# A two-FFN-and-attention block on one core: the order of work taken from a stored table of urgencies instead of a search of 600 random schedules

**Profiler page.** The page is one execution under the profiler, slowest core; times in us unless marked ns, Lnnn a source line. Parts: engine busy times, 40 slices in busy tenths (PEclk is TensorE's granted clock), DMA queues, the critical chain, the costliest instruction groups (busy, mean ns, idle before and its releaser), DMA issues.

```text
span 536.7 us, 9735 instructions
## 1 busy us (share of the span) xinstructions
PE 473.3 (88%) x2975; PEld 387.2 (72%) x2975; DVE 348.2 (65%) x1064; ACT 270.9 (50%) x612; POOL 282.8 (53%) x290
## 2 busy tenths in 40 slices
PE   8896889879989998999979899899999999798961
PEld 4785767767777787878868778777767877676851
DVE  5995884223566587799976789874887643344432
ACT  5861324545565554776554345485445555455520
POOL 4167273554565456540465557666555646455553
PEclk9998998998998999999998999999999999999997
DMA  8961222243421233320012322212444244344332
GB/s 245 379 214 50 59 89 75 79 134 103 123 78 52 90 102 100 94 54 21 31 61 77 91 56 63 66 60 76 105 116 122 93 120 128 90 135 116 93 91 68
DMA packets 74353, 53.68 MB, mean 100 GB/s; under 512 B 9664, under 2 KB 68928, under 8 KB 74304
## 3 DMA queue, kind: packets, MB, share of 16 engines
q1 hardware_dynamic: 66112, 36.26, 23.0%
q0 software_dynamic: 8192, 16.79, 10.3%
HBM read 26.87 MB, written 26.15 MB: 99 GB/s over the span
## 4 chain that ended last, share of the span: by engine, by line
PE 30%; DVE 9%; issue 5%; another core or an unknown queue 2%; ACT 2%; DMA 1%; POOL 1%; POOLq 0%; DVEq 0%; ACTq 0%
PE pool L885 8%; PE pool L874 4%; PE gu L842 3%; PE gu L840 3%; PE gu L841 3%; DVE X L1243 2%; PE pool L823 1%; PE pool L897 1%; DMA yg<-y_sorted,places 1%; PE gu L799 1%; POOL yg L1177 1%; PE gu L801 1%; PE gu L800 1%; DVE hs L1220 1%
## 5 line engine op out<-in xcount | busy, mean ns | idle before, releaser
L1156 POOL DMA_INDIRECT x_sorted<-xn,places x128 | 128.5, 1004 | 114.2 <-PE gu L842 39.6
L1177 POOL DMA_INDIRECT yg<-y_sorted,places x128 | 124.8, 975 | 97.3 <-PE gu L842 38.5
L885 PEld LDWEIGHTS pool<-w,hT 128*128 128x128 f32 x708 | 88.2, 193 | 48.4 <-issue 46.5
L885 PE MATMUL pool<-w,hT 128*128 x708 | 101.7, 287 | 22.7 <-ACT hT L1036 12.1
L1220 DVE TENSOR_TENSOR hs<-gs,gu 128x512 f32<-128x512 f32 x92 | 61.0, 665 | 90.7 <-ACT gs L1030 61.9
L1030 ACT ACTIVATE gs<-gu 128x512 f32<-128x512 f32 x124 | 72.1, 584 | 75.9 <-PE gu L801 30.1
L840 PE MATMUL gu<-w,xbt_hi 128*128 x177 | 83.6, 472 | 1.0 <-DVE hs L1224 0.5
L1011 ACT ACTIVATE ys<-pool 128x256 f32<-128x256 f32 x92 | 34.3, 375 | 87.6 <-PE pool L885 56.4
L841 PE MATMUL gu<-w,xbt_lo 128*128 x177 | 70.6, 399 | 0.0
L1036 ACT ACTIVATE hT<-pool 128x512 f32<-128x512 f32 x92 | 53.2, 579 | 34.4 <-PE pool L874 20.6
L842 PE MATMUL gu<-w,xbt_hi 128*128 x177 | 70.5, 398 | 0.0
(11 more groups left out here) (132 smaller groups left out, 797.3 us busy)
## 6 DMA issues: line engine op xcount, KB each, us to landing
xb<-x_sorted SPq DMA_DIRECT2D x85, 128.0 KB
y_sorted<-ys SPq DMA_DIRECT2D x85, 128.0 KB
x_sorted<-yg SPq DMA_DIRECT2D x6, 512.0 KB, 6.5
X<-x_dram SPq DMA_DIRECT2D x8, 256.0 KB, 4.6
x_sorted<-xn,places POOLq DMA_INDIRECT x128
yg<-y_sorted,places POOLq DMA_INDIRECT x128
out_dram<-X SPq DMA_DIRECT2D x8, 256.0 KB
raw<-gate_w_dram SPq DMA_DIRECT2D x4, 256.0 KB, 4.8
```

The lines of the kernel that those rows point to most:

```text
L885: mm = pe.matmul(dst[:, j * D:(j + 1) * D], hT[r % 2][:, at:at + P], w_flat[:, bass.ds(expert[r][j] + 2 * GU + half * D, D)], start=half = ...
L1156: nc.gpsimd.indirect_dma_start(x_sorted[l, g], bass.IndirectOffsetOnAxis(places[l, g][:, k, t:t + 1], 0), xn[:, b, t % T], None).then_inc( ...
L1177: nc.gpsimd.indirect_dma_start(yg[slot][:, k, t], None, y_sorted[l, g], bass.IndirectOffsetOnAxis(places[l, g][:, k, at:at + 1], 0)).then_ ...
```

**Old kernel.**

| what | value |
|---|---|
| median of three runs (lowest, highest) | 536.97 us (533.19, 540.45) |
| profiled execution, its span | 538.52 us, 536.7 us |
| mean granted clock of TensorE in it | 0.975 |
| TensorE multiply busy | 473.3 us (88%) |
| VectorE / GpSimd / ScalarE busy | 348.2 / 282.8 / 270.9 us |
| 128 scatters, mean of one | 128.5 us, 1004 ns |
| 128 gathers, mean of one | 124.8 us, 975 ns |
| 92 `hT_copy` of a pair, mean of one | 53.2 us, 579 ns |
| `down`, 708 matmuls: busy, idle before them | 101.7 us, 22.7 us |

**Computes.**

```python
def _L0_ffn_ref(x, ...):                 # E_ROUTED = 8, TOP_K = 2, I = 256, h = 128
    shared = jnp.einsum('bsi,hi->bsh', silu(x @ shared_gate.T) * (x @ shared_up.T), shared_down)
    probs = jax.nn.sigmoid(jnp.einsum('bsh,eh->bse', x, router_w) + routing_bias)
    scores, indices = jax.lax.top_k(probs, TOP_K)
    scores = scores / jnp.sum(scores, axis=-1, keepdims=True)
    w = zeros((t, E_ROUTED)).at[arange(t)[:, None], idx].add(sc)
    g = silu(jnp.einsum('th,ehi->tei', xf, gate_w)); u = jnp.einsum('th,ehi->tei', xf, up_w)
    return shared + jnp.einsum('tei,eih,te->th', g * u, down_w, w).reshape(b, s, h)

x = x + 0.5 * ffn(layernorm(x))          # layer 1 of the kernel
x = x + attn(layernorm(x))               # layer 2: rope, kv = k^T v, num / den, conv over v, gate, Wo
x = x + 0.5 * ffn(layernorm(x))          # layer 3
```

**Patch.** The partition into groups, the pieces, the tiles and the instructions of each piece are the same. Layer and group become one number in all names and semaphores of the routing. The search goes; each family of pieces gets its shift from one letter of a stored text, in steps of 0.1, so the lists of all engines differ. The hand-over behind a piece of TensorE is 20 instead of 16, behind one of another engine 14 instead of 16, and behind `hT_copy` 11 more, for the address of the expert's weights (one unit of the plan is 10 ns). These numbers act on the order alone.

```diff
-GROUPS = {1: ((0, 2), (2, 5), (5, 8)), 3: ((0, 2), (2, 5), (5, 7), (7, 8))}
+GROUPS = (((1,0),(1,1),),((1,2),(1,3),(1,4),),((1,5),(1,6),(1,7),),((3,0),(3,1),),((3,2),(3,3),(3,4),),((3,5),(3,6),),((3,7),),)
-PACE, HOP, NEAR = 160, 16, 10
+PACE, HOP, NEAR = 160, 14, 10
+HOP_PE, ADDRESS = 20, 11
-ROUNDS, SEED = 600, 1
+LETTERS = "".join(chr(c) for c in range(35, 126) if c not in (39, 92))
+URGENCY = (
+    "HPP]OPc}]ZPIXXhGLHQLbTiP^FACPHNFN?K>Ea<F7]9-NB`HTdKP@.D>IZdGReJF=QH8H@XB;VOgWQ_ZP%JIXPTQgPRRPI`SS9HWOa##5Y`f7O"
...
-        op(("hT_copy", r), "ACT", 50, ("hidden_turn", r), back("down", 2))
+        op(("hT_copy", r), "ACT", 48, ("hidden_turn", r), back("down", 2), lands=ADDRESS)
...
+    def hop(self, key):
+
+        return HOP_PE if self.ops[key][0] == "PE" else HOP
+
...
     def search(self):
 
-
         serial = {key: n for n, key in enumerate(self.ops)}
-        plain = {key: (self.urgency(key), self.stage(key), serial[key]) for key, o in self.ops.items() if o[0]}
-        family = {key: self.family(key) for key in plain}
-        families = sorted(set(family.values()), key=str)
-        rng = np.random.default_rng(SEED)
-        best, shift = None, {}
-        for n in range(ROUNDS):
-            trial = dict(shift)
-            if n:
-                for i in rng.integers(len(families), size=rng.choice((1, 3, 10, 40))):
-                    trial[families[i]] = rng.normal(0, 1.2) if rng.random() < 0.8 else 0
-            rank = {key: (u + trial.get(family[key], 0), *more) for key, (u, *more) in plain.items()}
-            if self.schedule(rank) and (best is None or max(self.end.values()) <= best[0]):
-                best, shift = (max(self.end.values()), rank), trial
-        self.schedule(best[1])
+        families = list(dict.fromkeys(self.family(key) for key, o in self.ops.items() if o[0]))
+        shift = {f: (LETTERS.index(c) - 44) / 10 for f, c in zip(families, URGENCY, strict=True)}
+        self.schedule({key: (self.urgency(key) + shift[self.family(key)], self.stage(key), serial[key])
+                       for key, o in self.ops.items() if o[0]})
...
-                t = max(t, end[n] + (o[3] + HOP if o[0] != engine else 6))
+                t = max(t, end[n] + (o[3] + self.hop(n) if o[0] != engine else 6))
...
         def after(key):
 
-            return end[key] + ops[key][3] + HOP if key in end else None
+            return end[key] + ops[key][3] + self.hop(key) if key in end else None
```

More of the change, by code:

```diff
@@ L31 @@
 NA = 5
-GROUPS = {1: ((0, 2), (2, 5), (5, 8)), 3: ((0, 2), (2, 5), (5, 7), (7, 8))}
-NG = {l: len(GROUPS[l]) for l in (1, 3)}
-GROUP_LIST = [(l, g) for l in (1, 3) for g in range(NG[l])]
+GROUPS = (((1,0),(1,1),),((1,2),(1,3),(1,4),),((1,5),(1,6),(1,7),),((3,0),(3,1),),((3,2),(3,3),(3,4),),((3,5),(3,6),),((3,7),),)
+NG = len(GROUPS)
 XT, XB, HB, YB, GB, YG, ROOMS, POOL = 6, 5, 4, 3, 3, 3, 2, 4
-PACE, HOP, NEAR = 160, 16, 10
+PACE, HOP, NEAR = 160, 14, 10
+HOP_PE, ADDRESS = 20, 11
 LOADED, COLD = 4, 340
@@ L39 @@
 WARM = 20
-ROUNDS, SEED = 600, 1
-BLANK = 2 * T * D
[L44 to L63, removed]
+LETTERS = "".join(chr(c) for c in range(35, 126) if c not in (39, 92))
+URGENCY = (
+    "HPP]OPc}]ZPIXXhGLHQLbTiP^FACPHNFN?K>Ea<F7]9-NB`HTdKP@.D>IZdGReJF=QH8H@XB;VOgWQ_ZP%JIXPTQgPRRPI`SS9HWOa##5Y`f7O"
+    "T`]I?ZPPq}L176PTWA=[GZW1P>OJVc8BEZHf=hlkQKkPNTRgFYt?XNCOMK?QGTXHMKSZC8T+][HMUP_9M6d;_ETWNcPKKPUGYKFX9P^USWDT_["
+    "FAQcFPQXO`_fULJAZPRbeRXTsLSFOCTX#RNTXWRi^P<JD<IfBTXPQT>PL(a#SORKKPKrBCDIIP[W[[BFOS:8UARVwE[_X.?ZSOTFMG]F2SRPQ7"
+    "@Vi>QIXIQNWVbMKKX_;PPJJMN2TI0[F:WMNm5bQU;IWNWV_POcNDKNEPP[[>G[Y`6iCB#.PO2qHeD;YUMMSNPAK:}PdANP$Pl$ZI]lC5Pcc^jP"
+    "E8VE9RTKA1H@JE8]U}NPPWCe[[DDoF[k[_M}Qg;QIXKKgK.MFNVbv@OKUO@RV:PzzcXaSU^dQTM[JI=HyXG`lQR^MMG8w`JN#=F^t]7QNAWPR["
+    "JP+KL,HPb0NgFR8F`T`TRYlvHNEqN6QFCVMZINQiEJJFD809NH58BQnEQK_^LXI;UO=QFEdTPD8.^>bKwWZ^IUE`gEYZXNYB}`QZQCWeL?figu"
+    "n}cxDh[k{oPGSisZthkoRXa;DVE9L|4SZcsR?FZ9PR`:^a.MWb<maUAYXNX=(kHNNG3PVNHLR9ZMETT/L@NZ_T;WS4lQYHn_^F9(H^NBm[ec=m"
+    "PTtbf{FWGTI>IFUMLAhPB:NIiBLGNETRfCQE:hLNYMFUEfEPJSj1^M57DjSKkO[5PSFU<TDJDfyPTTaBPXLPSTR]#PNdD`XPIrX]PR[PWRYRNB"
+    "My]ZLjl[a]`QId3XofA?bVO]Nan;TMaBbUP&LRy6RQa4InMMMRy<DNW]3YJM=^rLReUPGVML4iVPqqPtOLWSLPik]OPiPYyaBSZ[aRKJ`SYLPM"
+    "sQGiUIVPbAON@MVbb9^USOPIZapUWNJEPl6YMhH]Q:X@ES`PIUPUrKXTiPnMeRok]A:mTHkS3BaGV`PXX[JI[TFWbaJd^NbMdRaPHSJ}4`GQVW"
+    "NfwNSPHXIdWYCnPbZM[XRvQZXXPPVPKP@>_MYcSdOOfVPaP?BRgQPJKJ9}qIT`ZLeb?_PVH<POLSaTPP7lQKPMOYxZAKYhh3LPRNTDP3M^bqI["
+    "CEBKUX4OScPFJDTPTPNP]qIAhAWQMEX3_]4HOoCJsRPLLfjD?ZSWLUHYYFX;]IPMP1S<PSn=SNS][,N@HMfNHPaPQ<C#nPeFTBObM^OP^T`F[N"
+    "dTTB;PMSa^BHF_QmPOKP]`P`A_[:b.Rt^FYGYVUJHCP}e#ZNZSVPk@JRD_peEq=U?JCmPeN[;_e5Ge;=v_;]WCiHVl>I`%:_7U>7NOPTQG[LIW"
+    "P#Kc5S}O:VK[Pk8O-kFb:oZZaSQZGRP}TJ{f|q]Yu7PnNRR`Po>JeNP]VT[QRB?M9TPLcKHeCN6UH^PNaD%VT)BJFPO>UXJP0PmLUCYGZaJeNo"
+    "Y@YPSTGPMPIFJGNWCP7OPG[DUH(JcL>hOLKCRGEPT=WPAbIONPqeKA6OCKFSBMCJY(IKdAN/KQF*PV=)K_=MGKZDPHFM]FJvUKMZOPS<Y;IbY;"
+    "<MeXNR9W7LP%RHHQaB5UFPOYPNHL_O1OPNTC;OmZCL:QOSU6wAJ}Oq,QQ8[NhZESAA@KaMr>iL[gDYB8PTS<hNS>xBPVK`Ibq}SSkLb.GSJV6^"
+    "PQnLb#R;-QeFKg}OH1>QISP`+NMd#*KP[?QKh$@}IB]6ZOUW_JVhL]=IwPLHgVLdOW-O]`E9ULNicRBCM@RZ.@gJ>Xs4PXSd]KBBEWE-IY)z:U"
+    "HLSKYD>IOZ]PPP@F*IGP8YZMCQFT^LAUG>Vf)PX<CWJF-XQWNPUaRFbUXaTK")
@@ L64, with blocks, pairs, width @@
+BLANK = 2 * T * D
+def blocks(g):
+    return 2 * T * len(GROUPS[g]) + E - 1
+def pairs(g):
+    return (blocks(g) + 1) // 2
+def width(g, n):
+    return min(2, blocks(g) - 2 * n)
+def tiles(g):
+    return T * len(GROUPS[g])
+ROOM = max(blocks(g) for g in range(NG)) * P
 LOADS = ([(("x", 0), 256, 1), (("squares",), 128, 1), (("router",), 4, 1), (("x", 1), 256, 1), (("tables",), 52, 1),
@@ L70, in group_of @@
 def group_of(l, b):
-    return next(g for g, (first, end) in enumerate(GROUPS[l]) if first <= b < end)
+    return next(g for g, members in enumerate(GROUPS) if (l, b) in members)
 class Plan:
@@ L81, in __init__ @@
         self.pair, self.first_pair = [], {}
-        for lg in GROUP_LIST:
-            self.first_pair[lg] = len(self.pair)
-            self.pair += [(*lg, n) for n in range(pairs(*lg))]
+        for g in range(NG):
+            self.first_pair[g] = len(self.pair)
+            self.pair += [(g, n) for n in range(pairs(g))]
         self.describe()
@@ L123, in describe @@
             op(("out", b), "SP", 47, *(("add", 3, b, s) for s in ("first", "second", "shared")))
[L124 to L128, removed]
+        for g in range(NG):
+            self.route(g)
+            self.experts(g)
+        for r, (g, n) in enumerate(self.pair):
+            self.routed(r, g, n)
     def norm(self, l, b, *needs):
@@ L140, in norm @@
             g = group_of(1, b)
-            free += tuple(("scatter", 1, g, n) for n in range(2 * tiles(1, g)))
+            free += tuple(("scatter", g, n) for n in range(2 * tiles(g)))
         op(("norm", l, b, 0), "ACT", 80, ("shift", l, b), *free)
@@ L169, in gated, with route @@
         self.op(("hid", u), "DVE", 60, ("silu", u))
-    def route(self, i, l, g):
+    def route(self, g):
         op = self.op
[L173 to L191, removed]
@@ new lines, in route @@
+        logits = [("bias", *member) for member in GROUPS[g]]
+        if g >= 2:
+            for key in logits:
+                e, length, needs, lands = self.ops[key]
+                self.ops[key] = (e, length, needs + [("probs", g - 2)], lands)
+        op(("clamp", g), "DVE", 32, *logits, ("weigh", g - 1) if g else None)
+        op(("sigmoid", g), "ACT", 31, ("clamp", g))
+        op(("inverse", g), "DVE", 47, ("clamp", g))
+        op(("probs", g), "DVE", 92, ("inverse", g), ("sigmoid", g))
@@ L192, in route @@
+        op(("best", g), "DVE", 116, ("probs", g))
+        op(("second", g), "DVE", 142, ("best", g))
+        op(("choose", g), "DVE", 13, ("second", g))
+        op(("count", g), "PE", 35, ("choose", g), ("cut_earlier",))
+        op(("based", g), "DVE", 106, ("count", g), ("table", g - 1) if g else None, ("place", g - 1) if g else None)
+        op(("place", g), "DVE", 74, ("based", g))
+        op(("table", g), "DVE", 85, ("based", g))
+        op(("weigh", g), "DVE", 53, ("second", g))
         free = ()
-        if i < ROOMS:
-            free = (("blank", i),)
-        else:
-            other = GROUP_LIST[i - ROOMS]
-            free = (("pair_turn", self.first_pair[other] + pairs(*other) - 1),)
@@ L198, in route @@
[L198 to L202, removed]
+        if g < ROOMS:
+            free = (("blank", g),)
+        else:
+            other = g - ROOMS
+            free = (("pair_turn", self.first_pair[other] + pairs(other) - 1),)
+        for n in range(2 * tiles(g)):
+            op(("scatter", g, n), "POOL", 126, ("place", g), *free, ("norm", *GROUPS[g][n // 2 // T], 1), lands=200)
+            free = (("scatter", g, n),)
@@ L203, in experts @@
+    def experts(self, g):
         op = self.op
-        done = [("store", self.first_pair[l, g] + n) for n in range(pairs(l, g))]
```

(135 more changed lines are left out.)

86 lines of the change are left out of this document (43 added, 43 removed).

**Forecast.** TensorE was taken to bound the kernel, leaving 63.7 us idle to move; 6.7 (second product's wait), 1.3 (rest of the middle), 2 (54 to 121 us) and 2 (end) make 12 us: 537.0 - 12 = 525.0 us, range 512 to 537.

**Effect.** Run time went down by 6.3%.

| | before | after |
|---|---|---|
| median (lowest, highest) | 537.0 us (533.19, 540.45) | 503.65 us (499.58, 507.42) |
| after / before, 95% interval | | 0.9367 [0.9326, 0.9408] |
| profiled execution, its span | 538.52 us, 536.7 us | 507.38 us, 505.2 us |
| TensorE busy, idle (span less busy) | 473.3, 63.4 us | 468.1, 37.1 us |
| mean granted clock | 0.975 | 0.983 |

A forecast was written before the change was run, and what follows sets the result against it.

The forecast's parts named there:

- The bound: Whole kernel: TensorE bounds it, 473.3 of 537 us being multiplies, so only its 63.7 us of doing nothing can move.
- the sum's choice of a cause: Middle 389 us: largest part with one cause is the routed pair's second product waiting, 13.4 us; half filled, 6.7 us.
- the one wait that the new hand-overs describe: Second product of a routed pair: 8.5 us for the copied hidden rows, 4.9 us for its own issue; 6.7 us gained.
- everything else that another order could do: Gains outside that wait: 1.3 us in the middle, 2 us between 54 and 121 us, 2 us at the end.
- between 54 and 121 us: Where first groups wait for routing and scatters: 2 of TensorE's 10.3 us idle gained.
- The first 54 us: Start of the kernel: bound by loads at DMA share 0.68, so its time stays.
- The end: Behind 510 us: 2 us gained; last store, eight gathers and landing stay, more shared-expert units may be left for it.
- Busy time: TensorE over the whole kernel: instructions stay the same, so its 473.3 us of multiplies cannot move.
- The forecast way to a slower kernel: Six group borders: late scatters or gathers, 1 us each, two per border, cost 12 us, giving 549; slower by over 2% 0.08.

**Why the forecast had the right sign and less than half of the size.**

**The main cause of the measured 33 us is the more thorough search for the order, not the longer planned hand-overs.** Four lists of work from 600 random sets (the kernel before, two more seeds, and one with the new hand-overs) took 533.7 to 543.5 us. Four lists from a table searched ahead of the build (the stored one, and three from searches of some 940,000 sets) took 502.6 to 520.8 us, two of them with the old hand-overs, one of these at 502.6 us against 503.7 us of the full change. The two sets do not touch. In the short searches TensorE idles 61 to 67 us, in the long ones 36 to 46 us, and its work is the same 2975 multiplies. What the table's own search looked like is not known; that a long one gives the time with the old hand-overs is what is shown. The long search also took worse sets on its way, which the old loop never does; how much is due to the number of sets and how much to this was not separated.

**Some of the 33 us is the luck of two lists.** The four short lists average 538.0 us, the four long ones 509.4: 28.6 us. The plan, which is what a search shortens, ends at 493.0 to 504.2 us for the short lists and at 474.8 to 477.5 us for the long ones. The change itself moved its plan by 15.5 us (493.0 to 477.5) and the kernel by 33: the chip takes 44 us more than the plan with the list of before and 26 us more with the stored one. Over all eight lists this loss is 26 to 50 us; the stored list loses least of all. Why one list loses more than another is not shown.

**The bound was named rightly.** TensorE was busy 473.3 of 536.7 us, and 26.4 of the 31.5 us that the profiled span lost are idle time of TensorE, at all places: 4.2 us up to 54 us, 4.8 us up to 121, 11.1 us up to the end of the last routed pair, 6.3 us behind it. (In the 40 slices of the profile before, four of those from the third to the 38th read 6 or 7 tenths, the others 8 and 9.)

**The step that failed is the sum's choice of a cause.** It took the one wait that the new hand-overs describe, 13.4 us between 121 and 510 us at the second product of a routed pair, gave back half of it, and left only 5.3 us for everything else that another order could do. The search had no term. Set against the sum's own terms, 8.0 us were forecast between 121 us and the last routed pair (6.7 for this wait, 1.3 for the rest) and 11.1 came; between 54 and 121 us 2 were forecast and 4.8 came; behind the last pair 2 and 6.3; in the first 54 us none and 4.2; of TensorE's busy time none and 5.2. So most of what the sum missed lay outside the stretch of this wait. Measured, this wait fell by 9.3 us (13.4 to 4.1; over the whole kernel 22.7 to 5.7), more than forecast; but that is not where the time is decided. With 600 sets and the new hand-overs it fell to 13.7 us, yet TensorE idled 67.2 us in the profiled execution against 63.4 before, and the kernel took 533.7 us. A long search with the old hand-overs left 13.6 us of it and idled 36.3 us; it won 11.3 us between 121 us and the last routed pair (29.2 to 17.9) with 10.4 us of this wait still there. So that the middle came near its forecast 8.0 us was luck as to the cause. With the old list kept and only this product moved one place back, the wait fell by 11.0 us, the turn of the next pair's hidden rows waited 4.5 us more, and 529.5 us were left: TensorE's idle time fell by 4.5 us, under half of what the wait's row promises.

**What the hand-overs add in time stays open.** From the turn of a pair's hidden rows to its second product they plan 0.11 us more (16 + 50 + 16 units became 20 + 48 + 11 + 14). They do lower this wait: 5.4 and 5.7 us against 13.6 and 14.5 us in long searches. The long lists with them took 503.7 and 510.5 us, without them 502.6 and 520.8 us; the means, 507.1 and 511.7 us, differ by less than two lists of one search, 18 us. With 600 sets the one list with them, 533.7 us, is the lowest of four, 3.3 us under the next, where the other three lie 6.5 us apart.

**The first 54 us were taken as bound by loads, and still gave 4.2 us.** The busy share of the DMA engines there is 0.67 after and 0.68 before, yet TensorE ran 285 multiplies instead of 265; over all eight lists it idles 4.2 to 10.5 us there with that share at 0.67 or 0.68. None of TensorE's waits in that stretch is put down to a transfer. The longest one before, 4.56 us, was for VectorE's product of the shared expert's hidden rows, which itself came right behind ScalarE's silu (start, length, in brackets idle time and releaser):

```profile
49.00 0.60 ACT L1030 ACTIVATE gs<-gu 128x512 f32<-128x512 f32 x1 [7.13 <-remote]
49.62 0.69 DVE L1224 TENSOR_TENSOR hs<-gs,gu 128x512 f32<-128x512 f32 x1 [3.45 <-issue]
50.37 0.79 PE L799 MATMUL gu<-xt_hi,sw_hi 128*128 128x512 f32 x1 [4.56 <-DVE hs L1224]
```

ScalarE had idled 7.13 us until a queue that the profile does not name ("remote") released it. So how much of the 4.2 us won there is due to the order and how much to such a pause is not settled. A high DMA share told that transfers were busy, not that TensorE waited for them.

**The end was sized too small.** It was forecast to give 2 us, since the chain of the last store, eight gathers and their landing was taken to stay and only some of the shared expert to be left for it. Four sequences instead of two now run behind the last routed pair. TensorE idles 8.4 us there instead of 14.7, and the last pair ends 36.6 us earlier for an end that is 5.1 us longer. In the chain of waits after, that store and the gathers no longer end the kernel: it goes through 6.2 us of an unnamed queue, then the shared expert's multiplies and VectorE's last sums. A try at the worth of this placing alone, with one sequence moved ahead again, took 519.5 us, but the replayed plan then differed in many places and idled 7.5 us more ahead of the end; so the part of the placing is not isolated.

**Busy time was taken as fixed, and fell by 5.2 us.** The granted clock rose from 0.975 to 0.983; the ungranted share of the span is 13.4 us before (0.025 x 536.7) and 8.6 us after (0.017 x 505.2), 4.8 us less. But this counts idle time too, and with 600 sets and the new hand-overs TensorE was busy only 467.8 us at a clock of 0.970. So the clock is not the whole account, and what lowered the busy time is not shown.

**The forecast way to a slower kernel, new stalls where in-order engines meet other lengths than the planned ones, did not decide the sign.** That the chip does not follow the plan is seen: two long lists with the old hand-overs were planned to end 0.7 us apart, and the second took 18 us more than the first, with 9.7 us more idle TensorE (46.0 against 36.3 us) and 10.8 us more busy time at a lower clock (475.3 against 464.5 us, 0.970 against 0.986). That late scatters or gathers at the group borders cause it is not shown. Both are far below the 537.0 us of before.

**What to carry to other kernels.**

Where fixed lists drive several in-order engines and one engine is busy for 88% of the span, the idle rest is a matter of the whole order, and a more thorough search ahead of the build can be worth several per cent (3 to 6 here): size it from all idle time of the bounding engine, stretch by stretch, and not from the one wait that a diff describes. A wait removed in one place can come back in other rows: here one product moved back took 11.0 us from its own wait and 4.5 us from the idle time. Add up the idle time of the engine before counting a wait as won. A plan's own end told long searches from short ones here, but two lists that it ends within 0.2% of each other lay 3.6% apart on the chip, so time several lists on the chip and keep the best.

**What the runs showed of the hardware.**

TensorE's clock differs between stretches of one execution and between executions of one kernel. Timeline of TensorE in the profile after, behind the last routed pair (start, length, in brackets the idle time before and its releaser):

```profile
483.91 0.40 PE L808 MATMUL gu<-xt_hi,sw_hi 128*128 128x512 f32 x1
484.14 0.40 PE L809 MATMUL gu<-xt_hi,sw_lo 128*128 128x512 f32 x1
484.38 0.39 PE L810 MATMUL gu<-xt_lo,sw_hi 128*128 128x512 f32 x1
484.61 3.73 PE L906 MATMUL pool<-swd,hs 128*128 128x128 f32 x32
492.32 0.79 PE L808 MATMUL gu<-xt_hi,sw_hi 128*128 128x512 f32 x1 [3.98 <-DVE hs L1229]
...
493.77 0.63 PE L808 MATMUL gu<-xt_hi,sw_hi 128*128 128x512 f32 x1
494.19 0.63 PE L809 MATMUL gu<-xt_hi,sw_lo 128*128 128x512 f32 x1
494.62 0.63 PE L810 MATMUL gu<-xt_lo,sw_hi 128*128 128x512 f32 x1
...
497.61 4.03 PE L906 MATMUL pool<-swd,hs 128*128 128x128 f32 x32
```

The stretches ahead of the idle 3.98 us, behind it, and next (the clock is the third number from the end):

```profile
483.90:488.34 4.44, 4.44 (x36) 4.11 (x34) 1.35 (x5) 0.69 (x2) 3.53 (x4) 1.00 0.22 59
492.32:497.60 5.28, 5.28 (x12) 4.12 (x13) 2.43 (x4) 0.60 (x1) 0.95 (x1) 0.50 0.23 65
497.60:501.70 4.10, 4.03 (x33) 3.83 (x31) 3.23 (x10) 0.60 (x1) 0.00 (x0) 0.93 0.00 0
```

Ahead of the idle time the same multiplies start 0.23 us apart, behind it 0.42 to 0.43 us apart: the engine came back at the lower of its two levels, 1.2 instead of 2.4 GHz, and the granted clock is 0.50 for 5.28 us, until it rises again in the next product (0.93). Twelve multiplies took these 5.28 us; at 0.23 us apart they would take about 2.8 us, so the lower level cost some 2.5 us here, an estimate from these rows. The Trainium skill, "TensorE: Matmul & The Clock Gate", Part 1: The HAM clock gate, says that the gate knows half and full rate, that half is the default and that activity releases it; this trace agrees on the two rates, with 0.43 against 0.23 us, and no run here shows what the default is.

Of the executions of the changed kernel, one had a span of 497.4 us at a mean clock of 0.995, another 505.3 us at 0.983: 7.9 us between runs of one program. The ungranted clock, summed over the span, differs by 6.1 us between them (0.017 x 505.3 less 0.005 x 497.4), but it counts idle time too, and a third execution had a span of 502.4 us at 0.993, so the clock alone does not tell the time. The Trainium skill, "TensorE: Matmul & The Clock Gate", Part 1: The HAM clock gate, says of the start of a kernel that the count of slow multiplies differs from run to run; no run here singles out the start, but the mean granted clock over the whole span is seen to differ.
